# The latents stage of a Perceiver layer: one merged layer norm, regrouped loads and stores, reordered products, and zero fills issued in a later stage

### Which function is being tuned?

```python
x = x + xattn(ctx_1024, _layernorm(x), gamma_x, beta_x, gamma_l, beta_l, Wq, Wkv, Wo)
x = x + mamba_block(_layernorm(x), ...)
x = x + ffn(_layernorm(x), ...)           # attention, then top-2 of 8 experts

def _layernorm(x, eps=1e-05):
    return (x - mean(x)) / sqrt(var(x) + eps)

def xattn(x, latents, gamma_x, beta_x, gamma_l, beta_l, Wq, Wkv, Wo):
    # x: [64, 257, 256] the context; latents: [64, 32, 256]
    xn = layer_norm(x, gamma_x, beta_x)
    ln = layer_norm(latents, gamma_l, beta_l)       # same eps, 1e-05
    q = ln @ Wq                                      # 256 -> 8 heads x 64
    k = concat(rope(xn @ Wk), ln @ Wk)
    v = concat(xn @ Wv, ln @ Wv)
    return softmax(q @ k.T) @ v @ Wo                 # q scaled by 64 ** -0.5
```

### What was edited?

The two norms of the latents become one: with v the variance of the rows, the product of both factors is 1/sqrt(v(1 + eps) + eps squared), so one set of statistics, one power and two passes are left for each chunk. The low parts of the weights are made by VectorE instead of GpSimd. Loads are split over two queues with a semaphore each, so that no engine waits for all of them. The 64 stores of 32 KB become 16 of 128 KB. TensorE transposes the next chunk between a chunk's query and key products, and the last row's products stand ahead of the last key products. The zero tile is set by GpSimd in mamba, and SyncE issues the fills there, behind the other loads. The diff is cut to its core.

```diff
-        n1 = sb("n1", [P, GRP, D])
+        cen = [sb(f"cen{i}", [P, 4, D]) for i in range(2)]
...
         @block.sync
         def _(sp):
-            for c in range(C):
+            def load_x(c):
                 sp.dma_start(X[:, 4 * c:4 * c + 4, :], io["x"][:, 4 * c:4 * c + 4, :]).then_inc(x_in[c], 16)
-            sp.wait_ge(w_in, 16 * WIN)
+
+            load_x(0)
+            sp.dma_start(wq[:, :, :], io["wq"]).then_inc(w_in[0], 16)
+            load_x(1)
+            load_x(2)
+            load_x(3)
             for n in ("cos", "wv", "sin", "wo"):
                 sp.dma_start(kv[n][tuple(slice(None) for _ in kv[n].shape)], io[n]).then_inc(a_in, 16)
             for c in range(C):
                 sp.wait_ge(ln_ready, c + 1)
-                for g in range(4 * c, 4 * c + 4):
-
-                    for b in range(BPG):
-                        sp.dma_start(xe[4 * g + b, 0:L, :], ln[L * b:L * b + L, g, :]).then_inc(stored, 16)
-            sp.wait_ge(last_ready, 4)
+                rows = xe[16 * c:16 * c + 16, 0:L, :].rearrange("(g b) l d -> b l g d", b=BPG)
+                for b in range(BPG):
+                    sp.dma_start(rows[b], ln[L * b:L * b + L, 4 * c:4 * c + 4, :]).then_inc(stored, 16)
...
         @block.gpsimd
         def _(pool):
             pool.memset(half[:, :], -0.5).then_inc(half_set, 1)
             pool.wait_ge(half_set, 1)
-
-            def power(i):
-                c = i // 2
-                pool.wait_ge(var, i + 1)
-                pool.tensor_tensor(rs[:, 4 * c:4 * c + 4], ve[:, 4 * c:4 * c + 4], half[:, 0:4], ALU.pow).then_inc(rstd, 1)
-
-            power(0)
-            power(1)
-            for i, (w, hi, lo) in enumerate(((wq, wqh, wql), (wk, wkh, wkl))):
-                pool.wait_ge(w_hi, i + 1)
-                pool.tensor_tensor(lo[:, :, :], w[:, :, :], hi[:, :, :].bitcast(F32), ALU.subtract).then_inc(w_lo, 1)
-            for i in range(2, 2 * C):
-                power(i)
-            pool.wait_ge(last_var, 1)
+            for c in range(C):
+                pool.wait_ge(var, c + 1)
+                pool.tensor_tensor(rs[:, 4 * c:4 * c + 4], ve[:, 4 * c:4 * c + 4], half[:, :], ALU.pow).then_inc(rstd, 1)
+                if c == 1:
+                    pool.wait_ge(last_var, 1)
+                    pool.tensor_tensor(ve2[:, 1:2], ve2[:, 0:1], half[0:B, 0:1], ALU.pow).then_inc(last_rstd, 1)
...
-                dve.wait_ge(aggr, 4 * (i + 1))
-                dve.tensor_scalar(ve[:, 4 * c:4 * c + 4], mv[:, 4 * c:4 * c + 4, 1], EPS, None, ALU.add).then_inc(var, 1)
+                dve.wait_ge(aggr, 4 * (c + 1))
+                dve.tensor_scalar(ve[:, 4 * c:4 * c + 4], mv[:, 4 * c:4 * c + 4, 1], 1.0 + EPS, EPS * EPS,
+                                  ALU.mult, ALU.add).then_inc(var, 1)
+
+            def normalise(c):
+                for i in range(4):
+                    g = 4 * c + i
+                    dve.scalar_tensor_tensor(cen[c % 2][:, i, :], X[:, g, :], mv[:, g, 0:1], gb[:, 2, :],
+                                             ALU.subtract, ALU.mult).then_inc(centred, 1)
+                dve.wait_ge(rstd, c + 1)
+                for i in range(4):
+                    g = 4 * c + i
+                    dve.wait_ge(centred, g + 1)
+                    t = dve.scalar_tensor_tensor(ln[:, g, :], cen[c % 2][:, i, :], rs[:, g:g + 1], gb[:, 3, :],
+                                                 ALU.mult, ALU.add)
+                t.then_inc(ln_ready, 1)
+
+            def weights_low(i, w, hi, lo):
+                dve.wait_ge(w_hi, i + 1)
+                dve.tensor_tensor(lo[:, :, :], w[:, :, :], hi[:, :, :].bitcast(F32), ALU.subtract).then_inc(w_lo, 1)
...
-            for c in range(C):
-                a, z = 4 * c, 4 * c + 4
-                dve.wait_ge(x_in[c], 16)
-                statistics(2 * c, c, X)
-                if c:
-                    low(c - 1)
-                dve.wait_ge(rstd, 2 * c + 1)
-                for g in range(a, z):
-                    dve.tensor_scalar(n1[:, g, :], X[:, g, :], mv[:, g, 0:1], rs[:, g:g + 1],
-                                      ALU.subtract, ALU.mult).then_inc(norm, 1)
-                dve.wait_ge(norm, z)
-                statistics(2 * c + 1, c, n1)
-                for g in range(a, z):
-                    dve.scalar_tensor_tensor(n1[:, g, :], n1[:, g, :], mv[:, g, 0:1], gb[:, 2, :],
-                                             ALU.subtract, ALU.mult).then_inc(scaled, 1)
-                dve.wait_ge(rstd, 2 * c + 2)
-                dve.wait_ge(scaled, z)
-                for g in range(a, z):
-                    t = dve.scalar_tensor_tensor(ln[:, g, :], n1[:, g, :], rs[:, g:g + 1], gb[:, 3, :], ALU.mult, ALU.add)
-                t.then_inc(ln_ready, 1)
-            low(C - 1)
...
+            statistics(0)
+            dve.wait_ge(g_in, 16)
+            normalise(0)
+            weights_low(0, wq, wqh, wql)
+            low(0)
+            weights_low(1, wk, wkh, wkl)
+            statistics(1)
+            normalise(1)
+            last_row()
+            low(1)
+            statistics(2)
+            normalise(2)
+            last_normed()
+            statistics(3)
+            normalise(3)
+            low(2)
+            low(3)
+            last_rotated()
...
+            pe.wait_ge(i_in, 16)
+            turn(0)
+            for c in range(C):
+                project(c, 0, wqh, wql)
+                if c + 1 < C:
+                    turn(c + 1)
+                if c == 2:
+                    last_turn()
+                if c == 3:
+                    last_project()
+                project(c, 1, wkh, wkl)
...
-                act.dma_start(d[tuple(slice(None) for _ in d.shape)], io[src]).then_inc(w_in, 16)
-            act.wait_ge(w_in, 16 * WIN)
-            for w, hi in ((wq, wqh), (wk, wkh)):
+            act.dma_start(ident[:, :], io["ident"]).then_inc(i_in, 16)
+            act.dma_start(gb[:, :, :], io["gb"]).then_inc(g_in, 16)
+            act.dma_start(wk[:, :, :], io["wk"]).then_inc(w_in[1], 16)
+            for d, src in ((edge, "edge"), (last, "ctx_last")):
+                act.dma_start(d[:, :], io[src]).then_inc(last_in, 16)
+
+            def weights_high(i, w, hi):
+                act.wait_ge(w_in[i], 16)
                 act.activation(hi[:, :, :], w[:, :, :], ACT.Copy).then_inc(w_hi, 1)
-            if kv["zeros"]:
-
-                act.wait_ge(x_in[C - 1], 16)
-                act.wait_ge(zero_set, 1)
-                for dram in kv["zeros"][:2]:
-                    act.dma_start(dram.rearrange("(p j) d -> p j d", p=P),
-                                  kv["zeros"][2][:, :].unsqueeze(1).to_broadcast([P, SLOTS // P, D])).then_inc(kv["zeros"][3], 16)
...
+            weights_high(0, wq, wqh)
+            weights_high(1, wk, wkh)
+            high(0)
+            for c in range(C):
+                queries(c)
+                if c + 1 < C:
+                    high(c + 1)
+                if c == 2:
+                    act.wait_ge(last_t, 1)
+                    act.activation(lastT[:, :, :], psL[:, 0, 0:2 * B].rearrange("p (k b) -> p k b", k=2),
+                                   ACT.Copy).then_inc(last_tout, 1)
+                keys(c)
...
             for d, src in later:
                 sy.dma_start(d[tuple(slice(None) for _ in d.shape)], io[src]).then_inc(s["later_in"], 16)
+            if zeros:
+                sy.wait_ge(s["zero_set"], 1)
+                for dram in zeros[:2]:
+                    sy.dma_start(dram.rearrange("(p j) d -> p j d", p=P),
+                                 zeros[2][:, :].unsqueeze(1).to_broadcast([P, SLOTS // P, D])).then_inc(zeros[3], 16)
             sy.wait_ge(s["later_in"], 16 * len(later))
 
         @block.gpsimd
         def _(pool):
             pool.memset(half[:, :], -0.5).then_inc(s["consts"], 1)
             pool.memset(pad[:, :, :, :], 0.0).then_inc(s["consts"], 1)
+            if zeros:
+                pool.memset(zeros[2][:, :], 0.0).then_inc(s["zero_set"], 1)
```

More of the change, by code:

```diff
@@ L43, in latents_phase @@
     C = 4
-    WIN = 5
     with ExitStack() as ctx:
@@ L60, in latents_phase @@
         rs = sb("rs", [P, GRP])
-        half = sb("half", [P, GRP])
+        half = sb("half", [P, 4])
         st2 = sb("st2", [B, 6])
@@ L64, in latents_phase @@
         ve2 = sb("ve2", [B, 2])
+        xc = sb("xc", [B, D])
         xl = sb("xl", [B, D])
@@ L73, in latents_phase @@
         psL = ctx.enter_context(nc.psum_tensor("l_psL", [P, 2, 512], F32))
-        x_in, w_in, gb_in, zero_set = [sem(f"l_x_in{c}") for c in range(C)], sem("l_w_in"), sem("l_gb_in"), sem("l_zero_set")
+        x_in, w_in, g_in, i_in = [sem(f"l_x_in{c}") for c in range(C)], [sem(f"l_w_in{i}") for i in range(2)], sem("l_g_in"), sem("l_i_in")
         half_set, stats, aggr, var, rstd = (sem("l_" + n) for n in ("half_set", "stats", "aggr", "var", "rstd"))
-        norm, scaled, ln_ready = sem("l_norm"), sem("l_scaled"), sem("l_ln_ready")
```

(145 more changed lines are left out.)

### What did one profiled run look like?

One profiled execution on the slowest core, in us unless ns is written; L12 is line 12 of the kernel. 1 busy time (PEld: TensorE's weight loads), 2 busy tenths in 40 slices (PEclk: granted clock), 3 DMA queues, 4 the chain that ended last, 5 costly groups with the idle time before them and its releaser, 6 DMA issues. The chain is left out here.

```text
span 1825.4 us, 31894 instructions
## 1 busy us (share of the span) xinstructions
PE 1478.5 (81%) x9766; PEld 1311.0 (72%) x9767; DVE 1347.0 (74%) x3329; ACT 852.6 (47%) x2279; POOL 732.4 (40%) x598
## 2 busy tenths in 40 slices
PE   2869999999999999868988886898950579966780
PEld 1657888888888888768878866788840579966780
DVE  5469999999999999568888855878761465576643
ACT  1336666666666656435656643333310246533340
POOL 2034444444444444214343335444417740054306
PEclk9989999999999999957777776767755679987895
DMA  9411010101011010020000000000004431121114
GB/s 326 125 38 34 26 32 26 32 27 32 26 29 29 26 32 27 4 80 1 1 0 0 0 1 1 1 1 0 1 0 184 147 103 34 46 92 46 35 35 138
DMA packets 51956, 82.97 MB, mean 45 GB/s; under 512 B 7040, under 2 KB 36800, under 8 KB 49856
## 3 DMA queue, kind: packets, MB, share of 16 engines
q1 hardware_dynamic: 31888, 41.34, 7.4%
q0 software_dynamic: 5376, 25.17, 4.0%
q10 hardware_dynamic: 14640, 15.82, 2.5%
HBM read 54.72 MB, written 27.59 MB: 45 GB/s over the span
## 5 line engine op out<-in xcount | busy, mean ns | idle before, releaser
L370 POOL TENSOR_TENSOR a_K<-a_r 128x512 f32<-128x512 f32 x128 | 174.8, 1366 | 239.6 <-DVE a_r L446 239.6
L1917 DVE CAST e_dh<-e_mid 128x256 fp32r<-128x256 f32 x168 | 82.3, 490 | 111.3 <-ACT e_mid L1872 111.3
L27 PE MATMUL a_psK<-a_xh,wkh 128*128 128x256 f32 x512 | 159.0, 311 | 1.4 <-DVE a_xl L427 1.4
L27 PE MATMUL e_ps<-e_xh,e_w1h 128*128 128x256 f32 x336 | 102.0, 303 | 64.9 <-ACT e_mid L1872 60.7
L29 PE MATMUL a_psK<-a_xh,wkl 128*128 128x256 f32 x512 | 145.9, 285 | 0.0
L28 PE MATMUL a_psK<-a_xl,wkh 128*128 128x256 f32 x512 | 145.6, 284 | 0.0
L633 PE MATMUL a_psS<-a_K,a_Q 128*128 128x289 f32 x512 | 138.2, 411 | 1.9 <-POOL a_K L370 1.9
L1872 ACT ACTIVATE e_mid<-e_ps,e_be 128x256 f32<-128x256 f32 x168 | 78.1, 475 | 108.4 <-DVE e_dl L1919 99.2
L922 DVE SCALAR_TENSOR_TENSOR m_acc<-m_pad,m_cols,m_acc 128x128 f32<-128x128 f32 x288 | 111.3, 457 | 19.0 <-ACT m_pad L1077 19.0
L412 DVE SCALAR_TENSOR_TENSOR a_cen<-a_C,a_mv,gb 128x256 f32<-128x256 f32 x128 | 119.3, 973 | 0.0
L27 PEld LDWEIGHTS e_ps<-e_xh,e_w1h 128*128 128x128 f32 x336 | 67.3, 200 | 70.9 <-ACT e_mid L1872 64.2
(11 more groups left out here) (311 smaller groups left out, 4951.5 us busy)
## 6 DMA issues: line engine op xcount, KB each, us to landing
a_C<-in_ctx SPq DMA_DIRECT2D x64, 256.0 KB, 2.6
e_w<-in_e_w POOLq DMA_DIRECT2D x16, 1024.0 KB, 5.3
token_rows<-zero ACTq DMA_DIRECT2D x1, 6400.0 KB, 25.0
expert_rows<-zero ACTq DMA_DIRECT2D x1, 6400.0 KB, 44.9
expert_rows<-e_yr SPq DMA_DIRECT2D x23, 256.0 KB, 2.2
e_xs<-token_rows SPq DMA_DIRECT2D x22, 256.0 KB
a_xt<-tail_values SPq DMA_DIRECT2D x64, 33.0 KB
X<-in_x SPq DMA_DIRECT2D x4, 512.0 KB, 7.7
```

Of the source, the lines that this page charges most:

```text
L27: eng.matmul(out, a[0], b[0], start=start, stop=False)
L370: pool.tensor_tensor(K[j % 2][:, 2 * G:2 * G + 2, 0:256], r1[G][:, :, :], r2[G][:, :, :], ALU.add).then_inc(s["keys"], 1)
L1917: dve.tensor_copy(dh[:, f, :], mid[f % 2][:, :]).then_inc(s["hi"], 1)
```

### How long did it take before?

| what | value |
|---|---|
| three runs | 1825.59, 1826.65, 1827.91 us (median 1826.65) |
| span of the profiled execution | 1825.4 us |
| busy share of the span: PE, PEld, DVE, ACT, POOL | 81%, 72%, 74%, 47%, 40% |
| latents phase, first statistics to last write of the keys | 6.53 to 99.85 us |
| cross-attention, first load issued | 100.47 us |
| PE busy in 0:20, 20:40, 40:60, 60:80, 80:100 us | 0.00, 5.53, 17.63, 17.63, 15.30 us |
| DMA share in 0:10 to 50:60 us, six stretches | 0.80, 0.80, 1.06, 1.08, 1.05, 0.94 |
| four first-norm statistics; aggregates; variance plus eps (DVE) | 1.41; 0.38; 0.17 us |
| one pass of four scaled subtracts or multiply-adds, later chunks (DVE) | 1.67 us |
| eight transposes of the first chunk (PE); of a later one | 1.94; 1.03 us |
| high part of a chunk (ACT); low part (DVE) | 1.02; 1.23 us |

### What was predicted before the run?

It took the first phase, a chain of four chunks that nothing later overlaps, as the bound: 20.3 us at the start, 7.1 between chunks and 1.5 at the end, less 1 for mamba, took 1826.65 to 1798.7 us, between 1793 and 1806.

### What happened to the run time?

The kernel now needs 1.6% less time.

The changed kernel took 1797.51 us (median of four runs, 1792.36 to 1805.28) against 1826.49 us before (four runs, 1825.59 to 1827.91): the ratio is 0.9835, with a 95% interval of 0.9809 to 0.9860, and the slowest of these runs is 20.3 us under the fastest of before. Run again later it took 1796.53 us, ratio 0.9837 (0.9809 to 0.9864). The span of the profiled execution is 1790.6 us, 34.8 us under the 1825.4 us of before. The eight times lie in two groups, four from 1792.36 to 1793.07 and four from 1799.99 to 1805.28, so each median is the middle between a run of one group and a run of the other.

What follows compares the result with a forecast made beforehand.

Steps and rivals of the forecast that it cites:

- ScalarE, blocked by the issue of a zero fill, held the first products: First phase: ScalarE issues the second fill for 19.69 us, splitting the first transposes only at 34.07 us; products begin at 36.41.
- the two norms and the weight splits on GpSimd held the rest of the start: First chunk: last pass took 5.71 us beside GpSimd's weight splits, 1.67 in later chunks; norms merged, two passes of 1.67.
- transposes between products: Between chunks of the first phase: transposes between query and key products hide TensorE's other three waits for the split, 7.1 us.
- the sum had 28.9: First phase: total saving of 28.9 us, from 20.3 at the start, 7.1 between chunks and about 1.5 at the end.
- products begin near 16.1 us: First phase's start: statistics from 6.53 us, two passes, transposes and split added up; products begin 20.3 us earlier.
- The end of the phase: Last row's products and rotation move ahead of the last key products; 2.3 us of TensorE work stays, about 1.5 us goes.
- The slower outcome that the prediction feared: Mamba: fills hold up its weights or code for as long as the longer fill, 44.9 us, giving 1844 us; chance 0.02 slower.
- The allowance of 1 us for the fills in mamba: Mamba: the fills add a memset and DMA traffic beside loads, for which 1 us is allowed.
- fewer and larger stores are worth nothing: End of the first phase: the stores were done before the last row's work, so fewer of them are worth nothing.

### Why was the prediction right, and where its sizes were off?

The prediction said that ScalarE, blocked by the issue of a zero fill, held the first products, that the two norms and the weight splits on GpSimd held the rest of the start, that transposes between products remove the later waits, and that the total falls to 1798.7 us. The time was 1797.5 us. The causes that it named were there, one of them mis-sized, but that the two totals lie 1.2 us apart is in part luck: no run took 1797.5 us, which is the middle between runs of 1792.6 and 1802.4 us, and two of the four runs lie just below the range of 1793 to 1806 us. The phase itself, whose end was the same to 0.04 us in a second trace, gained 30.9 us where the sum had 28.9.

**The main cause is the start of the products.** In the first phase they begin at 16.03 us instead of 36.41, which is 20.4 of the 30.9 us by which the phase became shorter. 11.4 us of it is ScalarE: the first transposes had ended at 22.71 us, and ScalarE split them only at 34.07, since its queue was issuing the second fill for 19.69 us. With the move of the fills as the only change, the phase became 10.9 us shorter and the kernel took 1811.4 us, ratio 0.9918 (0.9896 to 0.9941). With the fills put back on ScalarE in the changed kernel, the phase became 16.3 us longer.

**It is the issue, not the traffic.** With both fills issued in the same microseconds by SyncE, at a DMA share of 1.06, products began at 16.09 us and the phase was 0.3 us longer than in the changed kernel. The Trainium skill, in "DMA: Bandwidth & Descriptors", section "Issuing engines are not separate DMA queues", says that DMAs run on the same 16 DMA engines whoever starts them, and that spreading them over issuing engines saves only the sequencer's time to initiate them, usually small beside the transfer. The trace agrees on what the choice of the engine changes; the time itself was not small here, 15 to 20 us for a fill of 6.4 MB behind another one, whose own issue took 0.6 to 0.7 us.

**The other 9.1 us of the start are VectorE's.** The first chunk's rows were ready at 11.56 us instead of 20.62. With the two norms put apart again, products began 3.8 us later, so that much is the merged norm. The last pass over the chunk took 1.66 us instead of 5.71, which is 4.0 us: before, GpSimd was making the low parts of the weights at 14.73 to 19.55 us, in just this pass. The traffic of the fills was not the reason: with the fills moved alone the pass still took 5.68 us, and with the norms apart but the weights split on VectorE it took 1.67 us. Another 1.0 us is the first statistics, at 5.51 instead of 6.53 us, since they no longer wait for the norm's weights. The three add up to 8.9 us; the weight splits and the loads were not undone by themselves. For the slow pass, the Trainium skill's "GPSIMD Engine Reference", section "Specifications", says that GpSimd's SBUF interfaces are shared with VectorE, with contention where a VectorE instruction has two SBUF inputs. The pass is such an instruction, and the trace agrees: 5.71 us beside GpSimd, 1.66 us without it.

The forecast that products begin near 16.1 us met the 16.03 us of the trace because two misses cancel. The sum began with the statistics at 6.53 us and had no wait in it; in the trace they began 1.0 us earlier, and the first pass behind them then waited 0.79 us for the norm's weights, which took most of it back.

**The transposes between products were worth more than forecast.** The prediction counted TensorE's three waits for the split of the later chunks, 7.1 us, and the trace has them gone (20.8 us in four waits became 2.4 us in one). The term was mis-sized mainly because it left out TensorE's clock. With the transposes alone put back ahead of their products, the waits rose by 7.1 us, but the phase by 10.9 us: behind two of the three pauses the granted clock was lower, 0.82 to 0.84 at 45 to 55 us and 0.66 at 65 to 70 us. In the changed kernel TensorE does not pause from its first product to its last, and each of these stretches is at 1.00. Before the change the clock had fallen too, to 0.93 at 65 to 70 us and 0.73 at 70 to 75 us. At these shares the two stretches lost about 0.07 x 5 + 0.27 x 5 = 1.7 us, an estimate from those numbers; that is most of the 2.0 us by which the phase gained more than the 28.9 us that the prediction had summed for it.

**The end of the phase came as forecast.** The last row's products and rotation were to move ahead of the last key products, for 1.5 us in all. From the start of the last key copy to the next phase it took 1.2 us instead of 5.0, and 2.2 us of TensorE's work for that row moved ahead of it (0.33 us of transposes and 1.89 us of products), so 1.6 us went. The slower outcome that the prediction feared, fills that hold up mamba's weights for 44.9 us, did not come: mamba's first projection products began 17.5 us after its first load, against 17.3 us before, and mamba lasted 311.4 us against 322.9.

**The parts don't add up, and need not.** Undone one at a time, the fills' move is worth 16.3 us of the phase, the order of the transposes 10.9 and the merged norm 15.8, together 43.0 us where the whole change gains 30.9. The merged norm shows why. Putting the norms apart was expected to cost 4 to 5.5 us, for the first chunk alone; but in the new order VectorE normalises ahead of the low parts, so its longer chain made TensorE wait 3.1 and 4.5 us in later chunks as well, and run at a granted clock of 0.66 from 30 to 35 us and of 0.50 from 55 to 60 us. Once TensorE is the limit, each part that keeps it fed is needed.

**What was not shown.** The allowance of 1 us for the fills in mamba can't be read, since mamba itself varied by more than ten times that. That fewer and larger stores are worth nothing was not tried; the stores end well inside the phase in both traces. Putting the transposes back and the norms apart were single runs, so what they cost is read from one trace of each.

### What carries over to other kernels?

Issuing a large transfer right behind another one held its engine's instruction stream for 15 to 20 us here, so give it to a queue whose engine has nothing to do in that time; moving it to another stage was not needed (1799.2 us with the fills in the first phase on SyncE, 1797.5 us with them in mamba). Where TensorE is the limit, put the next chunk's transposes between the products of this one: without the pauses the clock also stayed up here, which was worth an estimated 1.7 us in the change and 3.4 us where the transposes alone were put back, on top of 7.1 us of pauses. Judge the parts of such a change by undoing each in the new kernel as well as by doing it alone in the old one, since they overlap.

### What did the runs show of the hardware?

Pauses of TensorE of only 2.4 us between full bursts can be followed by a fall of the clock, but need not be. The kernel before, the one with the fills moved alone and the one with the transposes put back have three such pauses each. Behind one, two and two of them came stretches at a granted clock of 0.66 to 0.84; behind the other four the clock stayed at 1.00. What decides it is open.

Mamba, whose code is the same but for the fills and their memset, lasted 310.0 to 322.9 us in eight traces, in two forms. In the three short ones (310.0, 310.6 and 311.4 us) the median product of 128 columns took 414 to 415 ns and that of 512 columns 394 ns; in the five long ones (316.8 to 322.9 us) it was 277 and 628 ns. In these traces 415 and 628 ns are about the medians under a granted clock of 0.50, and 277 and 394 ns those at 1.00, so the two forms have other products at the low clock. The products in the changed kernel (311.4 us), and with the fills in the latents phase on SyncE (318.9 us); durations are minimum, median and maximum in ns:

```profile
L27 PE MATMUL m_psA<-m_xh,m_wh x128: 272/415/455, 762.1 to 1017.7; 128*128 128x128 f32 x128
...
L27 PE MATMUL m_psA<-m_wh,m_xh x32: 392/394/735, 769.8 to 1028.0; 128*128 128x512 f32 x32
```

```profile
L27 PE MATMUL m_psA<-m_xh,m_wh x128: 272/277/456, 760.9 to 1028.8; 128*128 128x128 f32 x128
...
L27 PE MATMUL m_psA<-m_wh,m_xh x32: 388/628/735, 768.6 to 1035.8; 128*128 128x512 f32 x32
```

The fills alone don't decide it: with them in mamba it lasted 310.0, 310.6, 311.4, 316.8 and 317.0 us, without them 317.9, 318.9 and 322.9 us. What does, and whether it makes the two groups of times of the changed kernel, is open.
